# Moving the memory-read scaling from VectorE to ScalarE and GpSimd, and filling TensorE's pauses in the prologue of an attention + FFN kernel

**Trace summary.** One profiled execution on the slowest core, in us unless ns is written; L12 is line 12 of the kernel. 1 busy time (PEld: TensorE's weight loads), 2 busy tenths in 40 slices (PEclk: granted clock), 3 DMA queues, 4 the chain that ended last, 5 costly groups with the idle time before them and its releaser, 6 DMA issues. The chain is left out here.

```text
span 797.5 us, 18204 instructions
## 1 busy us (share of the span) xinstructions
PE 751.7 (94%) x7116; PEld 249.3 (31%) x7116; DVE 717.5 (90%) x878; ACT 646.8 (81%) x1189; POOL 151.2 (19%) x222
## 2 busy tenths in 40 slices
PE   7786899999999999999999999999999999999996
PEld 4533322222222222222222222222222223335554
DVE  4957899999999999999999999999999998677556
ACT  4334599999999999999999999999999998874442
POOL 5413152636100000000000000000000001234444
PEclk9779599999999999999999999999999999999998
DMA  5875302020000001000000000000000000000001
GB/s 154 273 199 126 88 23 76 22 76 23 23 23 23 22 23 38 26 23 22 23 23 22 23 23 23 23 23 23 23 23 22 23 3 2 2 1 1 28 28 53
DMA packets 22165, 33.84 MB, mean 42 GB/s; under 512 B 5760, under 2 KB 17920, under 8 KB 21504
## 3 DMA queue, kind: packets, MB, share of 16 engines
q1 hardware_dynamic: 21104, 27.44, 12.9%
q10 hardware_dynamic: 976, 5.24, 1.8%
HBM read 21.92 MB, written 9.96 MB: 40 GB/s over the span
## 5 line engine op out<-in xcount | busy, mean ns | idle before, releaser
L783 DVE TENSOR_REDUCE mx<-ps 128x1 f32<-128x1024 f32 x512 | 586.9, 1216 | 14.3 <-PE ps L1120 13.9
L654 ACT ACTIVATE prob<-ps 128x512 f32<-128x512 f32 x1024 | 556.4, 597 | 48.6 <-PE ps L1154 35.8
L1168 PE MATMUL ps<-prob,vop 128*32 128x256 f32 x4096 | 327.6, 392 | 9.9 <-ACT acc_sb L643 9.9
L1154 PE MATMUL ps<-qop,kop 51*128 51x512 bf16 x1024 | 310.3, 385 | 1.6 <-DVE attn L810 0.8
L1120 PE MATMUL ps<-kop,qop 48*128 48x512 f16 x1024 | 304.5, 390 | 4.9 <-DMA qop<-q_pieces 2.2
L1168 PEld LDWEIGHTS ps<-prob,vop 128*32 128x32 f32 x4096 | 81.1, 108 | 216.7 <-issue 108.4
L1154 PEld LDWEIGHTS ps<-qop,kop 51*128 51x128 f16 x1024 | 60.5, 94 | 213.9 <-ACT prob L654 180.9
L436 POOL TENSOR_TENSOR mpc<-mx,zeros 128x16 bf16<-128x16 f32 x32 | 7.2, 224 | 498.3 <-DVE mx L783 498.3
L1282 PE MATMUL ps<-qop,upT 128*128 128x512 f16 x256 | 59.5, 380 | 5.5 <-DVE rest L916 5.4
L1120 PEld LDWEIGHTS ps<-kop,qop 48*128 48x128 bf16 x1024 | 53.2, 94 | 15.6 <-issue 9.9
L478 POOL TENSOR_TENSOR prob<-rest,prob 128x512 f16<-128x512 f32 x24 | 28.1, 1181 | 35.4 <-ACT prob L626 35.4
(11 more groups left out here) (117 smaller groups left out, 426.2 us busy)
## 6 DMA issues: line engine op xcount, KB each, us to landing
qop<-q_pieces SPq DMA_DIRECT2D x64, 192.0 KB, 3.2
q_pieces<-pcs SPq DMA_DIRECT2D x16, 192.0 KB, 4.7
q_pieces<-upT SPq DMA_DIRECT2D x16, 192.0 KB, 3.4
xr<-in_L_attn_x SPq DMA_DIRECT2D x4, 512.0 KB, 5.7
k_pieces<-pck SPq DMA_DIRECT2D x12, 128.0 KB, 2.4
kop<-k_pieces SPq DMA_DIRECT2D x4, 384.0 KB, 4.9
out<-kop SPq DMA_DIRECT2D x3, 512.0 KB, 2.9
fraw<-in_L_ffn_W_up ACTq DMA_DIRECT2D x1, 1024.0 KB, 7.2
```

What stands on the lines that cost most here:

```text
L654: nc.scalar.activation(prob[:, t % PSLOTS, :], ps[:, 4 + slot_of(t) % 3, :], ACT.Exp, scale=SCALE).then_inc(prob_done, 1)
L783: v.tensor_reduce(mx[:, c % 2, p:p + 1], ps[:, 2 * (p % 2):2 * (p % 2) + 2, :], AX.XY, ALU.max, negate=True).then_inc(max_done, 1)
L1154: pe.matmul(ps[:, 4 + slot_of(t) % 3, :], kop[rows, b, HG * hg + j, key:key + P], qop[rows, c, j, :], start=True, stop=True).then_inc(scor ...
L1168: last = pe.matmul(ps[VW * j:VW * (j + 1), ACC, cols], vop[:, b, key_tile(t), HG * hg + j, :], prob[:, t % PSLOTS, cols], start=(group == ...
```

**Timings so far.**

| | before |
|---|---|
| time, median of 3 runs | 799.44 us |
| profiled execution | 799.39 us, span 797.5 us |
| busy over the span: TensorE, VectorE, ScalarE, GpSimd | 94%, 90%, 81%, 19% |
| first instruction of the 32 steps on TensorE | 89.26 us |

**Task.**

```python
# x: (2, 1024, 256); 32 query heads of width 8 over 8 key/value heads
q = x @ Wq.T; k = x @ Wk.T; v = x @ Wv.T
probs = softmax(einsum('bsqhd,bthd->bqhst', qh, kh) / sqrt(8))
a_dot = einsum('bqhst,bthd->bsqhd', probs, vh)
sigma_q = elu(q.reshape(b, s, 4, 64))
a_mem = sigma_q @ memory / (sigma_q @ memory_norm)      # the "memory read"
out = a_dot * (1 - w) + a_mem * w                       # w = sigmoid(memory_weight)
x = layernorm(x + out)
x = layernorm(x + ffn(x))   # ternary weights: round(W / mean|W|), silu(up) * gate, down
```

**Patch.** ScalarE copies the 260 columns of a memory read to a new SBUF tile `memn` (two buffers). VectorE only takes the four reciprocals, from `memn`. GpSimd multiplies and then adds. TensorE waits for the copy (`mem_copied`) where it waited for the product (`mem_scaled`). The copy of tile n waits until GpSimd has added tile n - 2. On ScalarE the copies of the first chunk stand ahead of `elu_exp(1)`, and the weight sums stand one place earlier. `keep_running` lets TensorE issue products of 256 columns whose result nobody reads, at five places of the prologue.

```diff
--- before.py
+++ after.py
@@ -116,6 +116,7 @@
         sig = [sb(f"sig{j}", [P, HALF]) for j in range(2)]
         amem = sb("amem", [P, 2, DM])
         rmem = sb("rmem", [P, 2, 4])
+        memn = sb("memn", [P, 2, 260])
         pieces = (pcs, [upT[:, j, :, :].rearrange("p k e -> p (k e)")[:, 0:PIECES * HALF].rearrange("p (a s) -> p a s", a=PIECES) for j in range(2)])
         xT = prob[:, 0:4, :].rearrange("p (k c) s -> p k c s", k=KC)
 
@@ -216,7 +217,7 @@
         neg_done, exp_done, sig_done = sem("neg_done"), sem("exp_done"), sem("sig_done")
         pc_out = [[sem(f"pc_out{j}_{n}") for n in range(2)] for j in range(2)]
         pk_out = [sem(f"pk_out{hs}") for hs in range(2)]
-        mem_ready, mem_scaled, xr_done = sem("mem_ready"), sem("mem_scaled"), sem("xr_done")
+        mem_ready, mem_copied, xr_done, mem_divided = sem("mem_ready"), sem("mem_copied"), sem("xr_done"), sem("mem_divided")
         w_step, rm_step = sem("w_step"), sem("rm_step")
         kop_in = [sem(f"kop_in{c}") for c in range(4)]
 
@@ -419,11 +420,18 @@
             set_operands(0)
             set_operands(1)
 
-            def add_mem(ch):
-
-                for st in range(TPC):
+            def add_mem(ch, sts=range(TPC)):
+
+                for st in sts:
                     n = TPC * ch + st
-                    pool.wait_ge(mem_scaled, n + 1)
+                    num = memn[:, n % 2, :].rearrange("p (f c) -> p f c", f=2)
+                    pool.wait_ge(mem_copied, n + 1)
+                    pool.wait_ge(rm_step, n + 1)
+                    pool.tensor_tensor(amem[:, n % 2, :].rearrange("p (f m k) -> p f m k", f=2, m=2),
+                                       num[:, :, 0:P].rearrange("p f (m k) -> p f m k", m=2),
+                                       rmem[:, n % 2, :].rearrange("p (f m) -> p f m", f=2).unsqueeze(3).broadcast_to([P, 2, 2, DKV]),
+                                       ALU.mult).then_inc(mem_divided, 1)
+                    pool.wait_ge(mem_divided, n + 1)
                     pool.tensor_tensor(xr[:, n, :], xr[:, n, :], amem[:, n % 2, :], ALU.add).then_inc(xr_done, 1)
 
             def split_max(i, c):
@@ -450,8 +458,9 @@
                     add_mem(0)
                     add_mem(1)
                 if ch == 2:
-                    add_mem(2)
+                    add_mem(2, range(0, 2))
                     split_max(0, 0)
+                    add_mem(2, range(2, TPC))
                 if ch == 3:
                     add_mem(3)
 
@@ -558,6 +567,15 @@
                                      ps[:, proj_bank(ch, V), 0:TPC * DKV].rearrange("p (t h d) -> p t h d", t=TPC, h=NH),
                                      ACT.Copy).then_inc(v_done, 1)
 
+            def copy_mem(ch, sts=range(TPC)):
+
+                for st in sts:
+                    n = TPC * ch + st
+                    act.wait_ge(mem_ready, n + 1)
+                    if n >= 2:
+                        act.wait_ge(xr_done, n - 1)
+                    nc.scalar.activation(memn[:, n % 2, :], ps[:, mem_bank(ch, st), 0:260], ACT.Copy).then_inc(mem_copied, 1)
+
             def elu_exp(ch):
 
                 for j in range(2):
@@ -586,11 +604,14 @@
             middle(1, 1)
             copy_v(0)
             copy_v(1)
+            copy_mem(0)
             elu_exp(1)
             for w in range(3):
                 act.dma_start(raw_as(w, first_raw(w)), f_dram[w]).then_inc(f_in[w], 16)
+            copy_mem(1)
             copy_x(2)
             high(2, 2)
+            sum_weight(0)
             high(2, 0)
             high(2, 1)
             middle(2, 0)
@@ -600,14 +621,15 @@
             copy_x(3)
             high(3, 2)
             copy_v(3)
-            sum_weight(0)
+            sum_weight(1)
+            copy_mem(2)
             high(3, 0)
             high(3, 1)
             middle(3, 0)
             middle(3, 1)
             elu_exp(3)
-            sum_weight(1)
             sum_weight(2)
+            copy_mem(3)
 
             def high_pieces(g):
 
@@ -740,19 +762,12 @@
                 dve.wait_ge(mem_in, 64)
                 v.tensor_scalar(memd[:, 0:P], memd[:, 0:P], w1[:, 2:3], None, ALU.mult).then_inc(w_step, 1)
 
-            def scale_mem(ch, st):
+            def flip_mem(ch, st):
 
                 n = TPC * ch + st
-                num = ps[:, mem_bank(ch, st), 0:260].rearrange("p (f c) -> p f c", f=2)
-                dve.wait_ge(mem_ready, n + 1)
-                rm = rmem[:, n % 2, :].rearrange("p (f m) -> p f m", f=2)
-                v.reciprocal(rm, num[:, :, P:P + 2]).then_inc(rm_step, 1)
-                dve.wait_ge(rm_step, n + 1)
-                if n >= 2:
-                    dve.wait_ge(xr_done, n - 1)
-                v.tensor_tensor(amem[:, n % 2, :].rearrange("p (f m k) -> p f m k", f=2, m=2),
-                                num[:, :, 0:P].rearrange("p f (m k) -> p f m k", m=2),
-                                rm.unsqueeze(3).broadcast_to([P, 2, 2, DKV]), ALU.mult).then_inc(mem_scaled, 1)
+                dve.wait_ge(mem_copied, n + 1)
+                v.reciprocal(rmem[:, n % 2, :].rearrange("p (f m) -> p f m", f=2),
+                             memn[:, n % 2, :].rearrange("p (f c) -> p f c", f=2)[:, :, P:P + 2]).then_inc(rm_step, 1)
 
             def take_rest(ch, j):
 
@@ -957,13 +972,16 @@
             take_rest(1, 1)
             scale_keys(1)
             for st in range(TPC):
-                scale_mem(0, st)
+                flip_mem(0, st)
             elu(1)
             early_maxima(range(0, 2))
             for st in range(TPC):
-                scale_mem(1, st)
                 early_max(2 + st)
-            early_maxima(range(6, 8))
+                if st:
+                    flip_mem(1, st - 1)
+            early_max(6)
+            flip_mem(1, 3)
+            early_max(7)
             take_rest(2, 2)
             early_max(8)
             take_rest(2, 0)
@@ -974,8 +992,10 @@
             early_maxima(range(11, 13))
             take_rest(3, 2)
             for st in range(TPC):
-                scale_mem(2, st)
                 early_max(13 + st)
+                if st:
+                    flip_mem(2, st - 1)
+            flip_mem(2, 3)
             take_rest(3, 0)
             early_max(17)
             take_rest(3, 1)
@@ -985,12 +1005,14 @@
             elu(3)
             for st in range(TPC):
                 early_max(20 + st)
-                scale_mem(3, st)
+                if st:
+                    flip_mem(3, st - 1)
                 if st == 0:
 
                     dve.wait_ge(fsum_all, 1)
                     v.tensor_scalar(wscale[:, :, 0], ps[:, MISC, 0:3], 1.0 / (DE * DM), Q_EPS, ALU.mult, ALU.add).then_inc(fscale_step, 1)
 
+            flip_mem(3, 3)
             dve.wait_ge(fscale_step, 1)
             v.tensor_scalar(wscale[:, :, 1], wscale[:, :, 0], 0.5, None, ALU.mult).then_inc(fscale_step, 1)
             v.tensor_scalar(wscale[:, :, 2], wscale[:, :, 0], -0.5, None, ALU.mult).then_inc(fscale_step, 1)
@@ -1055,7 +1077,7 @@
                     pe.wait_ge(rest_done, split_nth(ch, 2))
                     pe.wait_ge(v_done, ch + 1)
                 if st >= 2:
-                    pe.wait_ge(mem_scaled, n - 1)
+                    pe.wait_ge(mem_copied, n - 1)
                 for f in range(2):
                     last = pe.matmul(ps[:, mem_bank(ch, st), 130 * f:130 * (f + 1)], sig[f][:, P * st:P * (st + 1)],
                                      memd[:, :], start=True, stop=True)
@@ -1064,7 +1086,7 @@
             def turn_x(ch, kc):
                 pe.wait_ge(x_in[ch], 16)
                 if ch == 2:
-                    pe.wait_ge(mem_scaled, TPC * ch)
+                    pe.wait_ge(mem_copied, TPC * ch)
                 if ch == 3:
                     pe.wait_ge(rest_done, split_nth(2, 2))
                     pe.wait_ge(v_done, 3)
@@ -1080,6 +1102,11 @@
                 for k in range(2):
                     last = pe.transpose(ps[:, BOUND_BANKS[b], P * k:P * (k + 1)], spread[:, k, :], identf[:, :])
                 last.then_inc(top_ready, 1)
+
+            def keep_running(bank, n):
+
+                for _ in range(n):
+                    pe.matmul(ps[:, bank, 0:2 * P], identb[:, :], ones[:, :].bitcast(BF16), start=True, stop=True)
 
             def project(ch, j):
 
@@ -1313,10 +1340,14 @@
             project_v(0)
             project_v(1)
             turn_bound(1)
+            pe.wait_ge(const_ready, CONSTS)
+            pe.wait_ge(rest_done, split_nth(1, 2))
             for st in range(TPC):
+                if st:
+                    keep_running(1, 6)
                 read_memory(0, st)
-            pe.wait_ge(rest_done, split_nth(1, 2))
             pe.wait_ge(scale_step, 6)
+            keep_running(1, 18)
             early_scores(0)
             pe.wait_ge(v_done, 2)
             early_scores(1)
@@ -1337,6 +1368,8 @@
             turn_x(3, 0)
             early_scores(11)
             turn_x(3, 1)
+            pe.wait_ge(max_done, 11)
```

(9 more changed lines are left out.)

**Forecast.** In the prologue VectorE and TensorE at half clock were taken to alternate as the limit. Gains of 0.7 + 1.3 + 1.2 + 2.0 = 5.2 us, plus about 1 us from the first part, gave 793.3 us, range 789 to 797.5 us.

**After the run.** Slower: a run takes 0.52% more time than it did.

The changed kernel takes 804.28 us (median of 6 runs, 801.76 to 805.34) beside 799.43 us for the kernel before in the same session: a ratio of 1.0052, 95% interval 1.004 to 1.0064. It is slower by 0.5%: 4.2 us by the ratio, 4.85 us between the two medians. The prediction said 793.3 us and faster. The profiled execution took 804.25 us, with a span of 802.4 us (797.5 before).

A forecast was written before the change was run, and what follows sets the result against it.

The forecast's parts named there:

- 0.7 for the third: Third chunk: of the projection's shortening from 3.43 to near 1.9 us, its reads let about 0.7 us through.
- the copy chain was priced as a period per tile: First two chunks: GpSimd about 1.5 to 1.6 us per tile, period falls only 0.1 to 0.3 us; gain 0 to 2 us.
- That the copy chain of the first chunk delays the second chunk's elu and the first maxima by some 2 us: First chunk, ScalarE: the chain stands ahead of the exponentials, delaying the second chunk's elu and first maxima some 2 us.
- That the start of the steps carries over to the end: The 32 steps: every microsecond by which they start earlier should reach the end, as they run back to back.
- That ten unread products hold the clock at the projection near 57 us: Pause near 57 us: ten products hold the clock, so the projection takes near 1.9 instead of 3.43 us.
- One weight sum fewer and shorter periods in chunk 3, together 2.5 us: Fourth chunk: one weight sum fewer ahead of a ScalarE-ended wait, about 1.3 us; three or four periods, about 1.2 us.
- That the clock stays up into the steps, 2 us: Clock held from 79 us: first maxima wait 0.27 us or less, not 0.85; opening scores at full clock; about 2 us.
- The strongest way to the other side: Prologue: chain delays chunks 0 and 1 by 3 us, products block real work, steps slip; about 801 us; slower overall 0.05.

**Why the prediction was wrong.**

The main cause of the measured outcome: ScalarE's copy of a memory tile into one of two buffers has to wait until GpSimd has added the tile before the last, and this round trip goes through three engines. It makes ScalarE wait 13.4 us in the prologue, holds back the second chunk's elu, the transposes of chunk 2, the projection of chunk 3 and the start of the 32 steps, and leaves pauses on TensorE (2.15, 2.56 and 2.29 us) in or after which its clock falls to 1.2 GHz. With four buffers instead of two, and nothing else changed, the kernel takes 790.6 us instead of 804.28 us, which is 1.2% below the kernel before instead of 0.5% above it.

The forecast added up to a gain of 6.2 us: 1 for the first two chunks, 0.7 for the third, 1.3 + 1.2 for the fourth and 2.0 for the opening of the steps. (The first to the fourth chunk are chunks 0 to 3.) The two profiles show a loss of 4.9 us: 2.88 lost up to the end of the second chunk's reads, 3.13 lost from there to the first read of the fourth chunk, 1.87 gained from there to the steps, and 0.76 lost in their opening.

- **The step that failed: the copy chain was priced as a period per tile, 1.5 to 1.6 us set by GpSimd's work, and taken to bring the first two chunks a gain of 0 to 2 us.** The pace itself was right where GpSimd has no break, 1.37 us for a tile in the first chunk. But the chain is a round trip with two buffers: copy 0.39, reciprocal 0.17, multiplication 0.61, addition 0.72 us, and between copy and reciprocal a maximum of 1.2 us that stands ahead of it in VectorE's order. In the first chunk the second chunk's elu stands behind it on ScalarE, and the second chunk's reads start 2.04 us late (34.26 instead of 32.22 us) and end 2.88 us late instead of on time. In the third chunk the copies start at 69.18 us, the reciprocal at 70.11, the addition at 71.11, and the next copy only at 71.93 us, while GpSimd had been idle for 10.95 us. The projection behind these reads came 3.61 us late instead of 0.7 us early; 2.77 us of that had come with it from the chunks before.
- **That the copy chain of the first chunk delays the second chunk's elu and the first maxima by some 2 us.** Right in size: 2.13 us. Yet the sum booked no cost for it. With the elu put ahead of two of the copies the kernel took 800.07 us, so this one place of the order was worth 4.2 us, nearly the whole loss, the clock included.
- **That the start of the steps carries over to the end.** Right. The steps start 4.14 us later (93.40 instead of 89.26 us) and the span ends 4.9 us later. The steps themselves run at the same pace; the rest of the difference lies in their opening, which is at half clock until about 107 us (about 100 us before).
- **That ten unread products hold the clock at the projection near 57 us.** Half right. The projection took 1.93 instead of 3.43 us, and 3.64 us in the changed kernel without the products. But the clock was not held: it was at 0.50 from 59 to 62 us, the ten products ran partly at half clock (1.78 us, and 1.26 us with four buffers, where the clock was at 1.00), and it was back at 1.00 by the time the projection began, at 62.79 us. In chunk 3 the next projection took 3.75 instead of 1.95 us, after 2.56 us of waiting, so the clock cost there more than had been won.
- **One weight sum fewer and shorter periods in chunk 3, together 2.5 us.** Mis-sized but right in direction: from the first read of chunk 3 to the start of the steps it takes 6.86 us (86.54 to 93.40) instead of 8.73 us (80.53 to 89.26), a gain of 1.87 us. The clock is part of it, at 1.00 in this stretch until 92 us where it was at 0.50 before.
- **That the clock stays up into the steps, 2 us.** Wrong. It held at 1.00 from 80 to 92 us, as forecast, and fell in the last pause, the 2.29 us in which TensorE waited for the last copies. The steps then opened at 1.2 GHz.
- **The strongest way to the other side (the chain delays chunks 0 and 1 by 3 us, the unread products stand ahead of real work, the steps slip by 1 to 2 us, 801 us)** named the delay, with 2.88 us measured. Its part on the products is not borne out, and it was too small, since it left out the same wait in chunks 2 and 3 and the clock. All ways to a slower kernel together had a chance of 0.05.

The unread products were not the cause. Without them the changed kernel took 803.44 us beside 804.28 us, and added alone to the kernel before they gave 798.81 us beside 799.94 us. They do pay once the copies no longer wait: with four buffers 790.6 us with them and 795.96 us without. The Trainium skill, "TensorE: Matmul & The Clock Gate", section "What's actually happening", says that the array's clock is throttled by default and that activity releases it. The traces with four buffers agree: with the products TensorE was busy for 4.00 of the 4 us from 26 to 30 us, and the granted clock stayed at 1.00 from 34 to 50 us; without them it was busy for 1.84 of these 4 us, and the clock was at 0.55 from 34 to 50 us. With the products and two buffers it was 0.53, after the pause of 2.15 us. The length of a pause alone does not decide: in the kernel before, pauses of 1.83 and 2.10 us (before 70.56 and 77.58 us) left the clock at 1.00.

What stays open: how the 13.7 us split between the wait itself and the clock. Without products the wait was worth 7.5 us, but the clock changed in that pair too. That the reciprocal's place behind the maximum is a large part of the round trip is read from the trace; it wasn't tried alone. Nor was the place of the third chunk's copies behind a weight sum on ScalarE, which holds the first of them back for 1.7 us with two buffers and with four. And only four executions with four buffers were taken, 786.86 to 793.85 us, so the 13.7 us are known to some 4 us.

**What to carry to other kernels.**

When work moves from one engine to a chain of three, draw the loop that the buffers close (who has to finish before the first engine may write again) and add up the latencies around it, with whatever stands ahead of each link in its engine's order; two buffers are enough only if that sum is below two periods. Here it was 2.75 us in the third chunk (69.18 to 71.93 us), while TensorE reads two tiles in 1.9 us (0.96 us each, 69.61 to 70.57 us). Look then at what stands behind the first engine's wait in its own order, since all of it is delayed. Filler products on TensorE brought 5.4 us here once the waits of the copies were gone, and nothing that could be told before, so such pauses are to be closed first.

**What the runs showed of the hardware.**

- GpSimd multiplies 128x256 f32 with a broadcast operand in 0.61 us, where its addition takes 0.72 us and VectorE's multiplication of the same size, from PSUM, took 0.42 us. The Trainium skill, "GPSIMD Engine Reference", section "Elementwise — side-by-side cycle accounting", has GpSimd 1.96 times slower than VectorE for an addition of 2048 elements; here it is 1.45 times for a multiplication of 256 (0.61 / 0.42), with the difference that VectorE read one input from PSUM.
- The runs of one kernel spread with the clock: the four runs with four buffers took 786.86 and 787.66 us at a mean clock of 0.993 and 0.994, and 793.54 and 793.85 us at 0.983 and 0.982. The same kernel can thus take 6 to 7 us more (0.8%); where the slower two lost the clock isn't shown, for only the fastest has a trace.
- The clock fell once in the steps too: with four buffers TensorE had 0.00 us of work from 78 to 79 us, 0.61 from 79 to 80 us, and the granted clock was 0.63 from 80 to 81 us and 0.50 from 81 to 82 us, although TensorE was busy for 0.90 us of that last one.
